# Value matmuls three steps behind their scores, with four probability buffers and one copy of the query rows

**Profiler page.** The page is one execution under the profiler, slowest core; times in us unless marked ns, Lnnn a source line. Parts: engine busy times, 40 slices in busy tenths (PEclk is TensorE's granted clock), DMA queues, the critical chain, the costliest instruction groups (busy, mean ns, idle before and its releaser), DMA issues.

```text
span 547.3 us, 8941 instructions
## 1 busy us (share of the span) xinstructions
PE 489.4 (89%) x3410; PEld 252.1 (46%) x3410; DVE 321.3 (59%) x703; ACT 446.1 (82%) x553; POOL 54.1 (10%) x53
## 2 busy tenths in 40 slices
PE   1965779799999999999999999998999899999995
PEld 1864222222322232321212222376788788888884
DVE  6787594665724564423232124289976776666665
ACT  1557579689899988999999999986788778787883
POOL 4110300000000006000001300393000000000000
PEclk9989599899999999999999999999999999999999
DMA  7502010000000200000000300011112111211210
GB/s 208 155 15 65 0 21 18 4 11 11 13 11 5 63 12 1 13 5 8 3 7 2 68 1 12 0 30 38 41 56 60 38 44 41 73 53 44 64 52 19
DMA packets 17740, 18.98 MB, mean 35 GB/s; under 512 B 2256, under 2 KB 11392, under 8 KB 17568
## 3 DMA queue, kind: packets, MB, share of 16 engines
q1 hardware_dynamic: 17696, 18.39, 12.3%
HBM read 15.17 MB, written 1.11 MB: 30 GB/s over the span
## 4 chain that ended last, share of the span: by engine, by line
PE 43%; ACT 23%; issue 9%; DVE 5%; POOL 3%; SPq 1%; DMA 0%; ACTq 0%; DVEq 0%
ACT probs L501 20%; PE pv L1091 13%; PE ring L1074 12%; PE pv L1053 8%; PE ring L1036 4%; POOL w_parts L432 2%; PE misc L881 2%; DVE probs L850 2%; ACT h_sb L513 1%; POOL w_parts L430 1%; ACT h_hi L518 1%; SPq L356 1%; PE misc L992 1%; PE misc L971 1%; PE misc L981 1%
## 5 line engine op out<-in xcount | busy, mean ns | idle before, releaser
L501 ACT ACTIVATE probs<-ring 128x1024 f32<-128x1024 f32 (+10 forms) x316 | 270.4, 1011 | 31.1 <-PE ring L1036 30.5
L1053 PE MATMUL pv<-probs,v_op 128*32 128x512 f32 (+11 forms) x1376 | 162.4, 545 | 10.5 <-DVE probs L850 10.0
L1036 PE MATMUL ring<-q_op,k_op 64*128 64x512 bf16 (+11 forms) x688 | 108.2, 353 | 14.3 <-ACT probs L501 7.0
L513 ACT ACTIVATE h_sb<-ring,b1T 128x512 f32<-128x512 f32 x128 | 80.9, 683 | 34.9 <-PE ring L1074 29.5
L875 DVE TENSOR_TENSOR h_lo<-h_sb,h_hi 128x1024 fp32r<-128x1024 f32 x64 | 79.9, 1257 | 37.9 <-ACT h_hi L518 37.9
L850 DVE TENSOR_TENSOR probs<-probs,mask 128x400 f32<-128x400 f32 (+11 forms) x76 | 50.6, 691 | 82.4 <-ACT probs L501 82.1
L1036 PEld LDWEIGHTS ring<-q_op,k_op 64*128 64x128 bf16 x688 | 27.3, 94 | 146.3 <-ACT probs L501 121.3
L1074 PE MATMUL ring<-x_parts,w_parts 128*128 128x512 f32 x384 | 92.5, 390 | 0.0
L1091 PE MATMUL pv<-h_hi,w_parts 128*128 128x512 f32 x248 | 83.6, 398 | 4.8 <-issue 3.3
L1074 PEld LDWEIGHTS ring<-x_parts,w_parts 128*128 128x128 f32 x384 | 71.9, 188 | 15.9 <-issue 1.0
L518 ACT CAST h_hi<-h_sb 128x1024 fp32r<-128x1024 f32 x64 | 67.2, 1051 | 2.0
(11 more groups left out here) (127 smaller groups left out, 331.9 us busy)
## 6 DMA issues: line engine op xcount, KB each, us to landing
gb<-gates_dram SPq DMA_DIRECT2D x32, 256.0 KB, 3.2
raw<-in_L_ffn_w_dram SPq DMA_DIRECT2D x16, 256.0 KB, 2.9
sums<-o_sb SPq DMA_DIRECT2D x128, 16.0 KB
x_sb<-_attn_hidden_states_dram SPq DMA_DIRECT2D x4, 256.0 KB, 4.1
limrow<-limit_dram SPq DMA_DIRECT2D x1, 1024.0 KB, 10.0
out_dram<-x_sb SPq DMA_DIRECT2D x4, 256.0 KB, 2.4
wqkv<-in_L_attn_Wq_dram SPq DMA_DIRECT2D x1, 64.0 KB, 3.5
wqkv<-in_L_attn_Wk_dram SPq DMA_DIRECT2D x1, 64.0 KB, 3.3
```

Source lines behind the costliest of these rows:

```text
L501: nc.scalar.activation(to, of, ACT.Exp).then_inc(ring_drained, 1)
L513: ins = nc.scalar.activation(h_sb[:, m % 2, f, :], ring[:, s % 3, k, :], ACT.Gelu_apprx_tanh, bias=b1T[:, FT * (m % E) + f:FT * (m % E) + ...
L1036: ins = nc.tensor.matmul(to, k_op[rows, 2 * g + c, P * kt:P * kt + P], q_op[rows, u % 2, c, c0:QB], start=True, stop=True, tile_position=( ...
L1053: ins = nc.tensor.matmul(pv[32 * k:32 * k + 32, c0:QB], v_op[:, kt, col:col + 32], probs[:, n % 3, k, c0:QB], start=(kt == 0), stop=(kt == ...
```

**Timings so far.**

| what | value |
|---|---|
| measured time, median of 3 | 546.75 us |
| time of the profiled execution | 549.15 us |
| its span, first to last instruction | 547.3 us |
| TensorE matmul busy | 489.4 us (89%) |
| ScalarE busy | 446.1 us (82%) |
| VectorE busy | 321.3 us (59%) |
| GpSimd busy | 54.1 us (10%) |
| first and last exponential start | 53.9 us, 351.6 us |
| ScalarE busy from 310 to 360 us | 49.40 of 50 us |
| first product of the fourth expert starts | 367.82 us |
| mean granted TensorE clock | 0.98 |

**Reference program.**

```python
def attention(x):                      # x = layernorm(hidden)
    q = (x @ Wq + bq) * 8 ** -0.5      # [16 heads, 2048, 8]
    k = x @ Wk
    v = x @ Wv + bv
    scores = einsum('bqhd,bkhd->bhqk', q, k)
    # allowed: key's chunk of 100 <= query's chunk, or key <= query + 50
    attn = softmax(where(allowed, scores, -max))
    return einsum('bhqk,bkhd->bqhd', attn, v) @ Wo + bo

def experts(x):                        # x = layernorm(hidden + attention)
    p, idx = top_k(softmax(x @ gate_w.T), 2)
    h = gelu(x @ w1[idx] + b1[idx])    # 128 -> 512
    return sum((h @ w2[idx] + b2[idx]) * p)
```

**Patch.** LAG becomes 3 and the probability buffers become 4. The second copy of the query rows (`qst`, 8 KB per partition) goes, which is as much as the fourth probability buffer takes, so nothing behind it moves. As there is one copy, the split of the next block's queries starts two steps later, after its last reader. The normalisation of a finished block starts one step later. In GpSimd's list of what frees the slots of the split weights, the waits for the last scores and for the last values each come one expert earlier: expert 3 now waits for the last scores, which it did not do, and expert 4 for the last values.

```diff
-LAG = 2
+LAG = 3
+P_BUFS = LAG + 1
...
         for _k, _what in enumerate(("q_high", "q_mid", "q_low", "q_guard")):
-            at_step(_first[2] + 1 + _k, _what, _j + 1)
-        _when = (*(_first[NG] + 4 + k for k in range(NORM_PARTS)), _first[NG + 1] + 3, ...
+            at_step(_first[2] + 3 + _k, _what, _j + 1)
+        _when = (*(_first[NG] + 5 + k for k in range(NORM_PARTS)), _first[NG + 1] + 3, ...
...
-Q_OP_AT = PROBS_AT + 3 * G * QB * 4
+Q_OP_AT = PROBS_AT + P_BUFS * G * QB * 4
 QST_AT = Q_OP_AT + 2 * G * QB * 2
-Q_AT = QST_AT + 2 * TB * H * ROWS * 2
+Q_AT = QST_AT + TB * H * ROWS * 2
...
-        probs = place("probs", [P, 3, G, QB], F32, PROBS_AT)
+        probs = place("probs", [P, P_BUFS, G, QB], F32, PROBS_AT)
-        qst = place("qst", [P, 2, TB, H, ROWS], BF16, QST_AT)
+        qst = place("qst", [P, TB, H, ROWS], BF16, QST_AT)
...
             free = {0: (misc_read, MISC_USE["expert_weights", W_GROUPS - 1]),
                     1: (q_ready, NB),
                     2: (misc_filled, MISC_USE["q_operand", len(UNITS) - 1]),
-                    4: (ring_filled, SLOT[N_STEPS]),
-                    5: (pv_done, N_STEPS)}
+                    3: (ring_filled, SLOT[N_STEPS]),
+                    4: (pv_done, N_STEPS)}
...
-                    if n >= 3:
-                        act.wait_ge(pv_done, n - 2)
+                    if n >= P_BUFS:
+                        act.wait_ge(pv_done, n - P_BUFS + 1)
...
-                            to = probs[:, n % 3, :, c0:QB].rearrange("p (c r) n -> p c r n", r=2)
+                            to = probs[:, n % P_BUFS, :, c0:QB].rearrange("p (c r) n -> p c r n", r=2)
```

More of the change, by code:

```diff
@@ L126 @@
         for _k, _what in enumerate(("q_high", "q_mid", "q_low", "q_guard")):
-            at_step(_first[2] + 1 + _k, _what, _j + 1)
-        _when = (*(_first[NG] + 4 + k for k in range(NORM_PARTS)), _first[NG + 1] + 3, _first[NG + 1] + 4, _first[NG + 1] + 5,
+            at_step(_first[2] + 3 + _k, _what, _j + 1)
+        _when = (*(_first[NG] + 5 + k for k in range(NORM_PARTS)), _first[NG + 1] + 3, _first[NG + 1] + 4, _first[NG + 1] + 5,
                  _first[NG + 2] + 3, _first[NG + 2] + 4, _first[NG + 3] + 2, _first[NG + 3] + 3, _first[NG + 3] + 5, _first[NG + 3] + 7)
@@ L394, in _ @@
             nc.gpsimd.iota(iota_e[:], pattern=[[1, E]], base=0, channel_multiplier=0).then_inc(consts_ready, 1)
-            nc.gpsimd.memset(qst[:].rearrange("p b i h r -> p (b i h) r")[:, :, GUARD + 3:ROWS], 0.0).then_inc(zeros_ready, 1)
+            nc.gpsimd.memset(qst[:].rearrange("p i h r -> p (i h) r")[:, :, GUARD + 3:ROWS], 0.0).then_inc(zeros_ready, 1)
             for b in range(NB):
@@ L499, in _ @@
                             half = s - SLOT[n]
-                            to, of = probs[:, n % 3, 2 * half:2 * half + 2, c0:QB], ring[:, s % 3, :, c0:QB]
+                            to, of = probs[:, n % P_BUFS, 2 * half:2 * half + 2, c0:QB], ring[:, s % 3, :, c0:QB]
                         nc.scalar.activation(to, of, ACT.Exp).then_inc(ring_drained, 1)
@@ L614, in q_views @@
                 return (by_head(q_sb[:, TB * j:TB * j + TB, :]), by_head(left),
-                        qst[:, j % 2].rearrange("p i h r -> p (i h) r"))
+                        qst[:].rearrange("p i h r -> p (i h) r"))
             def q_high(j):
@@ L640, in q_guard @@
                         step(nc.vector.tensor_tensor(shift[:, tiles], shift[:, tiles], shiftb[:, r], ALU.subtract))
-                nc.vector.tensor_copy(qst[:, j % 2].rearrange("p i h r -> p (i h) r")[:, :, GUARD:GUARD + 3],
+                nc.vector.tensor_copy(qst[:].rearrange("p i h r -> p (i h) r")[:, :, GUARD:GUARD + 3],
                                       shiftb[:].rearrange("p c i h -> p (i h) c")).then_inc(q_ready, 1)
@@ L848, in _ @@
                         dve.wait_ge(ring_drained, SLOT[done + 1])
-                        p_cols = probs[:, done % 3, :, c0:c1]
+                        p_cols = probs[:, done % P_BUFS, :, c0:c1]
                         nc.vector.tensor_tensor(p_cols, p_cols,
@@ L964, in side @@
                             ins = turn(misc_bf[:, TB * c + i, :],
-                                       qst[:, j % 2, i, h:h + 2, :].rearrange("p h r -> p (h r)"), identb[:])
+                                       qst[:, i, h:h + 2, :].rearrange("p h r -> p (h r)"), identb[:])
                     ins.then_inc(misc_filled, 1)
@@ L1053, in values @@
                     ins = nc.tensor.matmul(pv[32 * k:32 * k + 32, c0:QB], v_op[:, kt, col:col + 32],
-                                           probs[:, n % 3, k, c0:QB], start=(kt == 0), stop=(kt == KEY_TILES[j] - 1),
+                                           probs[:, n % P_BUFS, k, c0:QB], start=(kt == 0), stop=(kt == KEY_TILES[j] - 1),
                                            tile_position=(0, 32 * k))
```

**Predicted.** ScalarE's exponentials, busy 270.4 us, were taken to set the attention stage's pace. From 546.75 us, less 5 us of mask waits, plus 1 (query split), 0.5 (GpSimd) and 0.5 (output copy): 543.75, predicted 543.8 us, range 540.5 to 547.3 us.

**After the run.** Change in run time: +2.2%.

The changed kernel takes 559.75 us (median of 4, 557.5 to 561.62) beside 546.9 us (546.3 to 548.28) for the kernel before: a ratio of 1.0215, 95% interval 1.0194 to 1.0237 (the two medians alone give 1.0235). It is about 2.2% slower; 543.8 us was forecast.

A forecast was written before the change was run, and what follows sets the result against it.

The forecast's parts named there:

- the sum: Whole kernel: 546.75 less 5 us of mask waits, plus 1, 0.5 and 0.5 us given back, making 543.75 us.
- later side work of VectorE: Attention stage: mask waits might return in other places as VectorE's side work is delayed, leaving only 1 us gained.
- One more step of slack takes away nearly all mask waits, 5 us of the 10: Attention stage: TensorE's waits for VectorE's masks, 10.0 us in all, nearly all removable; 5 us counted as gain.
- The query split costs about 1 us: Block 0: block 1's query split ends one step before TensorE turns it, with VectorE late; about 1 us lost.
- 0.5 us for GpSimd and 0.5 us for the later output copy: After the last scores: GpSimd's fifth expert split costs 0.5 us; last output copy, up to 1 us later, taken at half.
- two subtractions: VectorE's subtractions beside GpSimd's expert splits: 3.85 us against 2.35 us without it; about 0.5 us charged, most hidden.
- The strongest way to the other side: Mask waits absorbed or returning, 1 us gained; expert stage loses 3 us: about 548.7 us; slower by over 0.2%, chance 0.18.

**Why the prediction was wrong.**

**The main cause was not in the sum at all: the output copy moved onto the routing's step.** (A unit is one walk of 512 queries and 4 heads over their keys, a block is four units, and routing is the choice of experts for a finished block.) With a lag of three the last values of a unit, and so the copy of its output, fall two steps into the next unit. At the last unit of blocks 1, 2 and 3 that is the step at which VectorE routes the block before, and there the routing stood ahead of the copy. The copy then waited for ScalarE's exponential of the logits and for some 2 us of small operations; TensorE, whose next values need the one PSUM bank that the copy empties, stood still for 1.48 us. These three units took 4.1, 3.8 and 1.2 us longer, 9.1 of the 11.2 us by which the profiled executions differ. With the routing put behind the copy and nothing else changed, these units took 8.6 us less, the kernel took 552.66 us in place of 559.75, and the ratio to the kernel before fell from 1.0215 to 1.0107: 5.9 us by the ratios, 7.1 by the medians, so half of the loss or somewhat more. With the same collision made in the kernel before, at a lag of two, that kernel became 0.76% slower (0.53 to 0.99). The prediction named later side work of VectorE only as a possibility; it did not go through what else stands at the steps to which the copy moves.

**A wait was counted at its length, and its effect on the clock at nothing.** The sum has no term for TensorE's clock. During the wait at unit 7, and again at unit 11, TensorE's granted clock went from 1.0 to 0.5 for 6.8 us, that is from 2.4 to 1.2 GHz. Eight value matmuls then took 1.93 us in place of 1.06, and ScalarE, which sets the pace of this stage, ran dry for 1.75 us. Where the collision came without a fall it cost 0.9 or 1.2 us; with one, 2.3 to 4.1 us. The Trainium skill, "TensorE: Matmul & The Clock Gate", Part 1, says that the gate has just these two ratios and follows how busy the engine has been; these rows agree, as with the routing moved the waits and both falls were gone. But a wait of this length does not always bring one. From 140 to 143 us, just ahead of the first fall, TensorE was busy 1.58 of 3 us; at unit 15, with the same wait of 1.48 us, it was busy 1.61 of 3 us from 335 to 338 us, and the clock stayed at 1.0.

**"One more step of slack takes away nearly all mask waits, 5 us of the 10": wrong, the slack did not arise where VectorE is late.** The change moves TensorE's values and VectorE's masks by the same step. In VectorE's program the side work of the step before still stands right ahead of the mask that TensorE wants next, so only the time between the exponential and the mask grew. Where VectorE had waited for ScalarE this helped: beyond 110 us the waits for masks went from 3.2 us to none, and units 8 to 10 took 66.1 us in place of 68.2, in every kernel with a lag of three. In block 0 and at the first normalisation VectorE itself is late, and there they went from 6.8 to 9.8 us; the total stayed at 9.8 us beside 10.0. This is more than the scatter of single profiles: before 110 us they are 5.2 to 6.8 us in the four kernels with a lag of two, and 9.2 to 9.8 us in the three with a lag of three and the masks with it. With the collision and the late split removed, and the expert stage's 2.3 us left in, the kernel took 550.03 us, 0.41% over the kernel before; with VectorE's masks two steps behind and the values three, it took 544.47 us, 0.45% under it (0.23 to 0.68). So a gain was there to be had, but it needed the masks to stay where they were: that one step is worth 0.86 points of the ratio, 4.7 us.

**"The query split costs about 1 us": right in place, too small.** VectorE's split of the next block's query rows starts two steps later. TensorE waited 1.6 us for the last query rows of block 1, and VectorE, busy with them, was late with the masks behind, 0.96 us more; the clock fell there for 6.8 us. The turn from block 0 to 1 took 10.6 us in place of 7.0. How much it costs depends again on the clock: with the routing moved and the same late split, TensorE waited 0.5 us for the rows, the clock did not fall there, and the turn took 7.8 us. The late split alone, in the kernel before, cost 0.43% (0.26 to 0.60), 2.4 us; with block 1's rows split early again, on top of the routing moved, 0.66 points came back, 3.6 us.

**"0.5 us for GpSimd and 0.5 us for the later output copy": right in kind, 2.3 us in size.** From the last exponential to the end the kernel takes 197.1 us in place of 194.8. GpSimd's fifth split behind attention makes 1.5 us of it, by slowing two products of VectorE from 0.29 to about 1 us each; put alone into the kernel before, it cost 0.3% (0.2 to 0.4), 1.6 us. The sum had seen such a slowing in two subtractions, 1.5 us, and took most of it for hidden. The other 0.8 us are the one more set of value matmuls: between the first two expert passes 24 of them take 1.85 us where 16 took 1.09, and every kernel with a lag of three starts its second pass 0.8 to 0.9 us later behind the last exponential. The Trainium skill, "GPSIMD Engine Reference", Specifications, says that GpSimd shares its SBUF interfaces with VectorE, in contention with VectorE's instructions that read two SBUF inputs. The rows agree: beside GpSimd the product of two SBUF tiles slowed more than threefold, while the reciprocal, with one, kept its 0.94 us. Each of the two slow products ends 0.1 to 0.2 us after a subtraction of GpSimd (at 386.2 and 388.2 us, beside 386.0 and 388.0 us).

The strongest way to the other side named the waits that return as VectorE's side work is delayed, and priced them at 548.7 us. It had the kind of the failure, but none of the places, and neither the collision nor the clock.

**What to carry to other kernels.**

When a pipeline is made deeper, everything tied to the lag moves: list for each engine what then stands at the same step, in program order, and look for a short copy that frees a buffer behind a chain that waits for a third engine. Slack is gained only between the two programs whose distance grows; to relieve a producer that is late, leave its work at the old step and move the consumer alone. And a wait of 1.5 us of TensorE is not priced at 1.5 us where its clock may fall behind it.

**What the runs showed that was not expected.**

The times of kernels with such waits scatter more than those of the kernel before: 548.76 to 553.97 us over ten runs with the collision at a lag of two, beside 545.86 to 549.01 us over 25 runs of the kernel before on the same chip. A single profile is then no measure of the whole: the routing's kernel was profiled at 550.12 us, its fastest of four. The kernel before was profiled at 549.15 us, above all its other runs (549.01 us at most); its first three units took 27.2 us there, and 25.0 us in the profile of the kernel that differs from it only in GpSimd's list behind attention. So the differences between profiles place a loss, and the ratios of the times size it.

A releaser can be misnamed just where it matters. The three waits for the output copy stand in the summary of waits as TensorE's values waiting for ScalarE, 4.4 us in all; the copy's end, 0.15 us ahead of the matmul, tells what it was, and with the routing behind the copy all three are gone.
